# Group-norm attention on eight cores: the fourth chunk of N between the halves of y, xn by half tiles

## The chip, the cores and the metric

The kernel runs on all 8 NeuronCores of one Trainium2 chip. Each core takes 2 of the 16 images and works without any exchange with the others. The metric is the device time in microseconds of the slowest core. Engines are named as in the profile: PE (matmuls), PEld (its weight loads), DVE (vector), ACT (scalar), POOL (GpSimd) and SP (which issues the DMAs).

## The reference

For each image, x is 512 channels by 1024 tokens in fp32. With eight groups of 64 channels:

```python
xg = x.reshape(b, G, c // G, n)
xn = ((xg - mean) * rsqrt(var + EPS)).reshape(b, c, n) * gamma[:, None] + beta[:, None]
q, k, v = (einsum('oc,bcn->bon', w, xn) + bias[:, None] for w, bias in ((wq, bq), (wk, bk), (wv, bv)))
attn = softmax(einsum('bci,bcj->bij', q, k) / sqrt(c), axis=-1)
out = einsum('oc,bcn->bon', wp, einsum('bcj,bij->bci', v, attn)) + bp[:, None]
return x + out
```

## The kernel before, in words

The weights are multiplied together once: M = wk^T wq and N = wv^T wp^T, each 512x512. Per image the kernel then forms y = M xn (8 jobs of one PSUM bank, two halves of 512 tokens by 4 channel tiles), the scores (16 jobs), z = xn^T N (8 jobs) and the weighted sum of z (8 jobs). A job is one bank of 128x512. Its matmuls are 128x128 by 128x512. Every operand is split into a high and a low part (`_hi`, `_lo`), and each product takes three passes: hi by hi, hi by lo, lo by hi. Jobs go round six banks; a job may start only when DVE has emptied the bank of the job six before it (`claim`).

The order on each engine is written out by hand, and semaphores join the engines. At the start:

- SP issues the chunks of w_qk (k = 0 to 3), then those of w_vp between the tiles of x, in one queue.
- ACT makes the high part of each chunk (L392, L396), DVE the low part (L493); the low part of the second w_vp chunk is made by POOL (L225).
- PE runs nine warm-up matmuls on a tile of ones (L287), then M chunk by chunk (L272: hi by hi, then lo by hi and hi by lo), then chunks 0 and 1 of N, the group sums, the rest of N, and then y of the first image (L325).
- DVE takes the channel statistics of x (L518, L520). PE sums them over groups by a matmul with a block matrix of 1/64 (`group_sum`, L266): first the means, then, after four small DVE steps (L533 to L538), the variances. The values are split into high and low parts for it (`split_sum`), two matmuls for each sum.
- POOL raises the variance to the power -1/2 (L229); DVE forms scale and shift (`scale_shift`, L550 to L554). Then DVE normalises tiles 0 and 2 of x (L557) and ACT tiles 1 and 3 (L406), ACT makes `xn_hi` (L410) and DVE `xn_lo` (L493), whole tiles of 128x1024. The first half of y is run with the channel chunk k as its outer loop, so it can begin with the first tile of xn.

At N's end PE has, in this order: hi by hi of chunk 2, the second group sum, hi by hi of chunk 3, the rest of chunk 2 (waits for DVE's low part), the rest of chunk 3 (waits for DVE's low part), then y.

The second image's statistics and group sums run in the first image's shadow: its group sums stand after jobs 0 and 1 of the first image's weighted sum. At the very end the last output tile is done in two pieces, each one multiply (L737) and one add (L741), and is stored piece by piece.

Of the kernel before, what the change touches and what calls it, by code (L numbers as in the profile page):

```python
# [8 lines left out]
def groupnorm_attention(nc, x, w_qk, w_vp, wq_t, wk_t, wp, vectors, bias_rows, out):  # L9
# [6 lines left out]
    P = 128  # L16
# [22 lines left out]
    WARM_UPS = 9  # L39
# [12 lines left out]
    with ctx:  # L52
# [15 lines left out]
        group_mean = sb("group_mean", [P, P], f32r)  # L68
        sum_hi, sum_lo = sb("sum_hi", [P, CT], f32r), sb("sum_lo", [P, CT], f32r)
# [47 lines left out]
        vectors_ready = sem("vectors_ready")  # L117
        qk_hi_ready, qk_lo_ready = sem("qk_hi_ready"), sem("qk_lo_ready")
# [14 lines left out]
        sum_hi_ready, sum_lo_ready = sem("sum_hi_ready"), sem("sum_lo_ready")  # L133
# [7 lines left out]
        DVE_NORMALISES = (0, 2)  # L141
# [90 lines left out]
        def _(pe):  # L232
# [55 lines left out]
            pe.wait_ge(mean_filled, P // GC)  # L288
            for k in range(CT - 1):
# [21 lines left out]
            pe.wait_ge(vp_hi_ready, 4)  # L311
            weight_pass(n_banks, VP, 3, 0)
# [3 lines left out]
            pe.wait_ge(vp_lo_ready, 3)  # L316
            last_chunk(n_banks, VP, (1, 2), n_filled)

            def image(b, more):
# [9 lines left out]
                if b == 0:  # L329
                    for k in range(CT):  # L330
                        pe.wait_ge(m_drained, k + 1)
                        pe.wait_ge(xn_lo_ready, k + 1)
                        for c in range(CT):
                            if k == 0:
                                claim(first + c)
                            y_step(first + c, 0, c, k)
                for n in range(CT if b == 0 else 0, YJ):
                    claim(first + n)
                    for k in range(CT):
                        if n == 0:  # L340
                            pe.wait_ge(xn_lo_ready, CT * b + k + 1)
                        y_step(first + n, n // CT, n % CT, k)
# [46 lines left out]
        def _(act):  # L389
            for k in range(CT):  # L390
                act.wait_ge(qk_loaded[k], 16)
                act.activation(parts_hi[:, QK + k, :], qk_in[:, k, :], ACT.Copy).then_inc(qk_hi_ready, 1)  # L392
# [12 lines left out]
            def normalise(c):  # L405
                act.activation(x_in[:, c, :], x_in[:, c, :], ACT.Identity, bias=x_shift[:, c:c + 1],  # L406
                               scale=x_scale[:, c:c + 1]).then_inc(xn_by_act, 1)

            def split_xn(c):
                act.activation(xn_hi[:, c, :], x_in[:, c, :], ACT.Copy).then_inc(xn_hi_ready, 1)  # L410
# [12 lines left out]

            def image(b, more):
# [48 lines left out]
                if more:  # L473
                    act.wait_ge(norm_step, NORM_STEPS * (b + 2))
                    for c in range(CT):
                        normalise(c)
                        act.wait_ge(xn_by_act, 2 + CT * b + c + 1)
                        split_xn(c)
# [5 lines left out]
        def _(dve):  # L484
# [37 lines left out]
            def split_sum(n, values):  # L522
                dve.tensor_copy(sum_hi[:, :], values).then_inc(sum_hi_ready, 1)
                dve.wait_ge(sum_hi_ready, n)
                low(sum_lo[:, :], values, sum_hi[:, :]).then_inc(sum_lo_ready, 1)

            def channel_means_out(nb):
                dve.wait_ge(mean_ready, CT * (nb + 1))
                split_sum(2 * nb + 1, mean_var[:, :, 0])

            def group_mean_in(nb):
                dve.wait_ge(side_filled, 2 * nb + 1)
                dve.tensor_copy(mean_g[:, :], side[nb][:, 0:CT]).then_inc(norm_step, 1)  # L533
                dve.tensor_tensor(dev[:, :], mean_var[:, :, 0], side[nb][:, 0:CT], ALU.subtract).then_inc(side_drained, 1)
                dve.wait_ge(side_drained, 2 * nb + 1)
                dve.tensor_tensor(sq[:, :], dev[:, :], dev[:, :], ALU.mult).then_inc(norm_step, 1)
                dve.wait_ge(norm_step, NORM_STEPS * nb + 2)
                dve.tensor_tensor(sqv[:, :], sq[:, :], mean_var[:, :, 1], ALU.add).then_inc(norm_step, 1)  # L538
                dve.wait_ge(norm_step, NORM_STEPS * nb + 3)
                split_sum(2 * nb + 2, sqv[:, :])  # L540
# [15 lines left out]
            def normalise(c):  # L556
                dve.tensor_scalar(x_in[:, c, :], x_in[:, c, :], x_scale[:, c:c + 1], x_shift[:, c:c + 1],  # L557
                                  ALU.mult, ALU.add).then_inc(xn_by_dve, 1)

            def split_xn(nb, c):  # L560
                dve.wait_ge(xn_hi_ready, CT * nb + c + 1)
                low(xn_lo[:, c, :], x_in[:, c, :], xn_hi[:, c, :]).then_inc(xn_lo_ready, 1)
# [61 lines left out]
            dve.memset(group_mean[:, :].bitcast(f32), 0.0).then_inc(mean_zeroed, 1)  # L624
            dve.wait_ge(mean_zeroed, 1)
            for g in range(P // GC):
                rows = slice(g * GC, (g + 1) * GC)
                dve.memset(group_mean[rows, rows].bitcast(f32), 1.0 / GC).then_inc(mean_filled, 1)
# [44 lines left out]
            def image(b, more):  # L673
# [57 lines left out]
                def output(n, cols=slice(0, H), drained=None):  # L731
                    w = VJ * b + n
                    outputs = w if drained is None else drained - 1
                    dve.wait_ge(v_filled, w + 1)
                    if outputs > 0:
                        dve.wait_ge(out_ready, outputs)
# [3 lines left out]
                    dve.wait_ge(v_drained, w + 1 if drained is None else drained)  # L740
                    dve.scalar_tensor_tensor(x_res[w % RES][:, cols], turned[:, cols], g_col[:, n % CT:n % CT + 1],  # L741
                                             x_res[w % RES][:, cols], ALU.add, ALU.add).then_inc(out_ready, 1)
# [3 lines left out]
                if b == 0:  # L746
                    bias_products()
                    key_bias_half(0, 0)
# [27 lines left out]
                if more:  # L776
                    channel_means_out(b + 1)
# [39 lines left out]
                if not more:  # L817
                    for n, cols in enumerate(LAST_PIECES):
                        output(VJ - 1, cols, VJ * B + n)
# [35 lines left out]
```

## Time and profile before

| | |
|---|---|
| timed runs | 322.82, 321.68, 322.01 us; median 322.01 |
| profiled execution, its own time | 302.57 us |
| its span, slowest core (core 3) | 300.8 us |
| spans of the eight cores | 298.6 to 300.8 us |
| PE busy | 291.3 us (97%) |
| DVE, ACT, POOL busy | 215.0, 108.1, 5.6 us |
| chain that ended last | PE 93%, DVE 2%, DMA 2%, POOL 1%, ACT 1% |

A span runs from the first to the last instruction of a core; the time also holds what lies around it, 1.8 us here. In a timeline row, merged instructions stand in one line with their count, and the brackets at its end name the idle time of the engine ahead of them and what ended it. Matmuls overlap, so the distance from one start to the next is their pace, and the length of a single one (0.39 us) is not.

### The profile page before, as it was taken

The page shows a single profiled execution, that of the slowest core. Times are in us where ns is not written, and L with a number is a line of the kernel's source. Part 1 is how long each engine was busy: PE and PEld are TensorE (multiplying, and loading weights), DVE is VectorE, ACT ScalarE, POOL GpSimd, SP SyncE. Part 2 cuts the span into 40 slices and gives each one's busy share as a digit, 9 for nine tenths or more (in the row PEclk, how much of TensorE's full clock was granted, in tenths as well). Part 3 has the DMA queues.
Part 4 walks back from the last instruction along what each step waited for, and adds up shares of the span by engine and source line. Part 5 has one row for each costly group of instructions (what it writes and reads, how often), then busy time and mean ns, then how long its engine had stood idle before and what let it go on. Part 6 is the DMA issues. An engine that isn't in the chain of part 4 may idle for free.

```text
span 300.8 us, 3351 instructions; the slowest of 8 cores (298.6 to 300.8 us)
## 1 busy us (share of the span) xinstructions
PE 291.3 (97%) x1265; PEld 238.8 (79%) x1265; DVE 215.0 (71%) x414; ACT 108.1 (36%) x159; POOL 5.6 (2%) x8
## 2 busy tenths in 40 slices
PE   6998899999999999999999999999999999999994
PEld 4885688888888888888888888888888888888882
DVE  2696889998689999997898422122899899962232
ACT  3542743122169454614700122222395357300000
POOL 0014000000000000001000000000000000000000
PEclk9999999999999999999999999999999999999999
DMA  6997224082000000005402510000000000034221
GB/s 172 311 342 224 98 77 139 2 271 77 0 2 1 1 2 0 0 0 139 142 1 84 162 35 0 0 2 0 0 0 2 0 1 3 0 115 142 94 70 70
DMA packets 9232, 20.93 MB, mean 70 GB/s; under 512 B 1024, under 2 KB 1280, under 8 KB 9216
## 3 DMA queue, kind: packets, MB, share of 16 engines
q1 hardware_dynamic: 9216, 20.72, 22.2%
q8 instruction: 10, 0.16, 0.2%
q14 instruction: 6, 0.05, 0.0%
HBM read 16.52 MB, written 4.19 MB: 69 GB/s over the span
## 4 chain that ended last, share of the span: by engine, by line
PE 93%; DVE 2%; DMA 2%; POOL 1%; ACT 1%; issue 0%; DVEq 0%; POOLq 0%
PE bank L379 29%; PE bank L354 29%; PE bank L365 14%; PE bank L325 14%; PE bank L272 6%; DMA score<-w_qk 2%; POOL at_lo L225 1%; POOL rstd L229 1%; DVE at_lo L493 0%; ACT at_hi L392 0%; DVE aux L741 0%; ACT at_hi L396 0%; DVE aux L737 0%; DVE x_in L557 0%; ACT m_hi L401 0%
## 5 line engine op out<-in xcount | busy, mean ns | idle before, releaser
L379 PE MATMUL bank<-at_hi,yz_hi 128*128 128x512 f32 x128 | 50.0, 390 | 0.0
L379 PE MATMUL bank<-at_lo,yz_hi 128*128 128x512 f32 x128 | 49.8, 389 | 0.0
L354 PE MATMUL bank<-xn_hi,yz_hi 128*128 128x512 f32 x128 | 49.8, 389 | 0.0
L354 PE MATMUL bank<-xn_lo,yz_hi 128*128 128x512 f32 x128 | 49.8, 389 | 0.0
L354 PE MATMUL bank<-xn_hi,yz_lo 128*128 128x512 f32 x128 | 49.8, 389 | 0.0
L379 PE MATMUL bank<-at_hi,yz_lo 128*128 128x512 f32 x128 | 49.8, 389 | 0.0
L433 ACT ACTIVATE score<-bank,r_col 128x512 f32<-128x512 f32 x32 | 21.7, 686 | 37.6 <-PE bank L354 25.4
L493 DVE TENSOR_TENSOR at_lo<-score,at_hi 128x512 fp32r<-128x512 f32 (+1 forms) x37 | 27.8, 755 | 7.4 <-ACT at_hi L392 7.4
L438 ACT ACTIVATE score<-score 128x512 f32<-128x512 f32 x32 | 20.1, 627 | 25.9 <-DVE score L712 25.9
L379 PEld LDWEIGHTS bank<-at_hi,yz_lo 128*128 128x128 f32 x128 | 24.0, 188 | 5.0
L354 PEld LDWEIGHTS bank<-xn_lo,yz_hi 128*128 128x128 f32 x128 | 24.0, 188 | 5.0
L354 PEld LDWEIGHTS bank<-xn_hi,yz_lo 128*128 128x128 f32 x128 | 24.0, 188 | 5.0
L379 PEld LDWEIGHTS bank<-at_lo,yz_hi 128*128 128x128 f32 x128 | 24.0, 188 | 5.0
L354 PEld LDWEIGHTS bank<-xn_hi,yz_hi 128*128 128x128 f32 x128 | 24.0, 188 | 4.9
L689 DVE TENSOR_TENSOR bank<-score,bank 128x512 f32<-128x512 f32 x24 | 16.6, 691 | 15.8 <-ACT score L433 15.3
L379 PEld LDWEIGHTS bank<-at_hi,yz_hi 128*128 128x128 f32 x128 | 24.0, 188 | 4.9
L451 ACT ACTIVATE yz_hi<-bank,u_col 128x512 fp32r<-128x512 f32 x16 | 10.7, 691 | 46.6 <-PE bank L325 42.5
L737 DVE TENSOR_TENSOR aux<-bank,aux 128x512 f32<-128x512 f32 (+1 forms) x17 | 11.2, 660 | 20.5 <-PE bank L379 19.9
L325 PE MATMUL bank<-xn_hi,m_hi 128*128 128x512 f32 x64 | 24.9, 389 | 0.0
L325 PE MATMUL bank<-xn_lo,m_hi 128*128 128x512 f32 x64 | 24.9, 389 | 0.0
L325 PE MATMUL bank<-xn_hi,m_lo 128*128 128x512 f32 x64 | 24.9, 389 | 0.0
L365 PE MATMUL bank<-n_hi,xn_hi 128*128 128x512 f32 x64 | 24.9, 389 | 0.0
(85 smaller groups left out, 419.2 us busy)
## 6 DMA issues: line engine op xcount, KB each, us to landing
x_in<-x SPq DMA_DIRECT2D x8, 512.0 KB, 9.7
aux<-x SPq DMA_DIRECT2D x16, 256.0 KB, 3.9
out<-aux SPq DMA_DIRECT2D x15, 256.0 KB, 2.6
score<-w_qk SPq DMA_DIRECT2D x4, 512.0 KB, 7.5
aux<-w_vp SPq DMA_DIRECT2D x3, 512.0 KB, 13.2
score<-wq_t SPq DMA_DIRECT2D x1, 1024.0 KB, 12.6
score<-wk_t SPq DMA_DIRECT2D x1, 1024.0 KB, 6.5
score<-wp SPq DMA_DIRECT2D x1, 1024.0 KB, 6.3
```

What stands on the lines that cost most here:

```text
L225: pool.tensor_tensor(parts_lo[:, VP + 1, :], vp_in[1], parts_hi[:, VP + 1, :].bitcast(f32), ALU.subtract).then_inc(vp_lo_by_pool, 1)
L272: return pe.matmul(banks[t][:, :], l[:, first + k, tile(t)], r[:, first + k, H:2 * H], start=(k == 0 and m == 0), stop=(k == CT - 1 and m ...
L325: last = pe.matmul(acc(job)[:, :], l, r, start=(k == 0 and n == 0), stop=(k == CT - 1 and n == 2))
L354: last = pe.matmul(acc(first + S0 + n)[:, :], l, r, start=(k == 0 and m == 0), stop=(k == CT - 1 and m == 2))
L365: last = pe.matmul(acc(first + Z0 + t)[:, :], l, r, start=(k == 0 and m == 0), stop=(k == CT - 1 and m == 2))
L379: last = pe.matmul(acc(first + V0 + n)[:, :], l, r, start=(k == 0 and m == 0), stop=(k == NT - 1 and m == 2))
L433: act.activation(score[:, n % NT, :], acc(first + S0 + n)[:, :], ACT.Identity, bias=r_col[:, n % NT:n % NT + 1]).then_inc(s_drained, 1)
L438: act.activation(score[:, t, :], score[:, t, :], ACT.Exp, scale=SCALE).then_inc(exp_ready, 1)
L451: act.activation(y_hi[:, c, half(h)], acc(first + n)[:, :], ACT.Identity, bias=u_col[:, c:c + 1]).then_inc(y_hi_ready, 1)
L493: return dve.tensor_tensor(lo, src, hi.bitcast(f32), ALU.subtract)
L689: dve.tensor_tensor(col_max[:, :], score[:, t, :], col_max[:, :], ALU.max).then_inc(max_taken, 1)
L737: dve.tensor_tensor(turned[:, cols], acc(first + V0 + n)[:, cols], row_sum[n // CT][:, cols], ALU.mult).then_inc(v_drained, 1)
```

## The change

- 14 warm-up matmuls instead of 9.
- The high part of w_qk's chunk 0 is made half by ACT and half by DVE (`first_hi_by_dve`).
- The group sums are one fp32 matmul each, and the split of their values (`split_sum`, two DVE steps per sum, two sums per image) is gone.
- In DVE's order the mean's steps now come ahead of `m_in(2)`, and the variance ahead of `m_in(3)`.
- All of N's chunk 3 moves from ahead of y to between the two halves of the first image's y. ACT's and DVE's emptying of N's banks (`n_in`) moves with it, behind the first four banks of y.
- The first image's xn is made in half tiles of 512 tokens: all four tiles of the first half, then the second. DVE normalises tiles 1 and 3 instead of 0 and 2. `vp_lo(3)` follows the low parts of the first half, `u_col` stands ahead of the low parts of the second.
- The last output's two pieces are done as multiply, multiply, add, add instead of multiply, add, multiply, add.

```diff
-    WARM_UPS = 9
+    WARM_UPS = 14
...
             def group_sum(nb, n):
-                pe.wait_ge(sum_lo_ready, 2 * nb + n + 1)
+                if n == 0:
+                    pe.wait_ge(mean_ready, CT * (nb + 1))
+                else:
+                    pe.wait_ge(norm_step, NORM_STEPS * nb + 3)
...
-                for part in (sum_hi, sum_lo):
-                    last = pe.matmul(side[nb][:, 0:CT], group_mean[:, :], part[:, :],
-                                     start=(part is sum_hi), stop=(part is sum_lo))
-                last.then_inc(side_filled, 1)
+                values = mean_var[:, :, 0] if n == 0 else sqv[:, :]
+                pe.matmul(side[nb][:, 0:CT], group_mean[:, :], values, start=True, stop=True).then_inc(side_filled, 1)
...
             group_sum(0, 1)
-            pe.wait_ge(vp_hi_ready, 4)
-            weight_pass(n_banks, VP, 3, 0)
             pe.wait_ge(vp_lo_ready, 2)
             weight_pass(n_banks, VP, 2, 1)
             weight_pass(n_banks, VP, 2, 2)
-            pe.wait_ge(vp_lo_ready, 3)
-            last_chunk(n_banks, VP, (1, 2), n_filled)
...
                             y_step(first + c, 0, c, k)
+                    pe.wait_ge(vp_hi_ready, CT)
+                    pe.wait_ge(vp_lo_ready, 3)
+                    last_chunk(n_banks, VP, (0, 1, 2), n_filled)
...
-            for k in range(CT):
+            act.wait_ge(qk_loaded[0], 16)
+            act.activation(parts_hi[:, QK, 0:H], qk_in[:, 0, 0:H], ACT.Copy).then_inc(qk_hi_ready, 1)
+            for k in range(1, CT):
...
-            for c in range(CT):
-                if c in DVE_NORMALISES:
-                    act.wait_ge(xn_by_dve, DVE_NORMALISES.index(c) + 1)
-                else:
-                    normalise(c)
-                    act.wait_ge(xn_by_act, c // 2 + 1)
-                split_xn(c)
-            for t in range(CT):
+            for h in range(NH):
+                for c in range(CT):
+                    if c in DVE_NORMALISES:
+                        act.wait_ge(xn_by_dve, len(DVE_NORMALISES) * h + DVE_NORMALISES.index(c) + 1)
+                    else:
+                        normalise(c, half(h))
+                        act.wait_ge(xn_by_act, CT // 2 * h + c // 2 + 1)
+                    split_xn(c, half(h))
+            def n_in(t):
...
+                    if b == 0 and n == CT - 1:
+                        for t in range(CT):
+                            n_in(t)
...
+            dve.wait_ge(qk_loaded[0], 16)
+            dve.tensor_copy(parts_hi[:, QK, H:2 * H], qk_in[:, 0, H:2 * H]).then_inc(first_hi_by_dve, 1)
+            dve.wait_ge(first_hi_by_dve, 1)
...
-            channel_means_out(0)
+            dve.wait_ge(mean_ready, CT)
+            group_mean_in(0)
             m_in(2)
-            group_mean_in(0)
+            group_var_in(0)
             m_in(3)
-            group_var_in(0)
             vp_lo(2)
             scale_shift(0)
             dve.wait_ge(norm_step, NORM_STEPS)
-            normalise(DVE_NORMALISES[0])
+            normalise(1, 0)
+            split_first_xn(0, 0)
+            normalise(3, 0)
+            for c in range(1, CT):
+                split_first_xn(c, 0)
             vp_lo(3)
-            split_xn(0, 0)
-            normalise(DVE_NORMALISES[1])
-            for c in range(1, CT):
-                split_xn(0, c)
-            for t in range(CT):
-                n_in(t)
+            normalise(1, 1)
+            normalise(3, 1)
             dve.wait_ge(bias_rows_loaded[1], 16)
             gate(wq_t_loaded, 16)
             weight_times_bias(u_col, wq_t_in, bk_row, range(CT))
+            for c in range(CT):
+                split_first_xn(c, 1)
...
+                    for cols in LAST_PIECES:
+                        scaled(n, cols)
+                    for m, cols in enumerate(LAST_PIECES):
+                        dve.wait_ge(v_drained, w + 1 + m)
+                        added(n, cols)
```

## Rows read from the trace of the kernel before

**Rows 1.** Cores: microseconds from the first to the last instruction, mean granted clock

```profile
core 3: 300.8 us, clock 1.000
...
core 6: 300.0 us, clock 0.999
```

**Rows 2.** The page, part 1: busy time, share of the span and instructions

```profile
PE 291.3 (97%) x1265; PEld 238.8 (79%) x1265; DVE 215.0 (71%) x414; ACT 108.1 (36%) x159; POOL 5.6 (2%) x8
```

**Rows 3.** Timeline, PE, core 3: start us, length us, what, [idle before, releaser]

```profile
1.46 4.21 PE L287 MATMUL bank<-xn_lo 128*128 128x512 f32 x9 [1.46 <-DVE xn_lo L623]
6.89 2.05 PE L272 MATMUL bank<-at_hi 128*128 128x512 f32 x4 [1.23 <-ACT at_hi L392]
...
10.44 1.19 PE L272 MATMUL bank<-at_lo,at_hi 128*128 128x512 f32 x4
...
19.65 1.07 PE L272 MATMUL bank<-at_hi 128*128 128x512 f32 x4
...
23.99 1.20 PE L272 MATMUL bank<-at_hi,at_lo 128*128 128x512 f32 x4 [0.55 <-POOL at_lo L225]
...
25.94 0.17 PE L266 MATMUL bank<-sum_hi,group_mean 128*128 128x4 f32 x1
...
27.33 0.27 PE L266 MATMUL bank<-sum_hi,group_mean 128*128 128x4 f32 x1
...
29.13 1.19 PE L272 MATMUL bank<-at_hi,at_lo 128*128 128x512 f32 x4 [0.37 <-DVE at_lo L493]
...
32.65 0.50 PE L272 MATMUL bank<-at_hi,at_lo 128*128 128x512 f32 x1 [1.41 <-DVE at_lo L493]
...
34.59 0.39 PE L325 MATMUL bank<-xn_hi,m_hi 128*128 128x512 f32 x1
```

**Rows 4.** Chain that ended last, core 3: start us, length us, what

```profile
34.75 21.76 PE bank L325 x96
```

**Rows 5.** Timeline, PE, core 0, first matmuls

```profile
1.45 3.67 PE L287 MATMUL bank<-xn_lo 128*128 128x512 f32 x9 [1.45 <-DVE xn_lo L623]
5.46 1.18 PE L272 MATMUL bank<-at_hi 128*128 128x512 f32 x4 [0.34 <-ACT at_hi L392]
```

**Rows 6.** Timeline, ACT, core 6, second chunk of w_vp

```profile
19.46 1.06 ACT L396 ACTIVATE at_hi<-aux 128x1024 fp32r<-128x1024 f32 x1 [0.72 <-DMA aux<-w_vp]
```

**Rows 7.** Timeline, PE, core 6

```profile
23.10 1.19 PE L272 MATMUL bank<-at_hi,at_lo 128*128 128x512 f32 x4 [1.33 <-POOL at_lo L225]
...
33.74 0.39 PE L325 MATMUL bank<-xn_hi,m_hi 128*128 128x512 f32 x1
```

**Rows 8.** Timeline, DVE, core 3, statistics to first xn_lo

```profile
23.13 0.21 DVE L520 BATCH_NORM_AGGREGATE mean_var<-stats 128x2 f32<-128x12 f32 x1
...
26.25 0.16 DVE L533 COPY mean_g<-bank 128x4 f32<-128x4 f32 x1 [1.49 <-PE bank L266]
...
26.91 0.17 DVE L523 CAST sum_hi<-sqv 128x4 fp32r<-128x4 f32 x1
...
27.19 0.68 DVE L493 TENSOR_TENSOR m_lo<-bank,m_hi 128x512 fp32r<-128x512 f32 x1
27.79 0.15 DVE L544 TENSOR_SCALAR var_g<-bank 128x4 f32<-128x4 f32 x1
...
30.65 0.81 DVE L557 TENSOR_SCALAR x_in<-x_in,x_scale,x_shift 128x1024 f32<-128x1024 f32 x1
...
32.65 1.23 DVE L493 TENSOR_TENSOR xn_lo<-x_in,xn_hi 128x1024 fp32r<-128x1024 f32 x1
```

**Rows 9.** Timeline, ACT, core 3

```profile
32.52 1.23 ACT L406 ACTIVATE x_in<-x_in,x_shift,x_scale 128x1024 f32<-128x1024 f32 x1
...
44.16 2.43 ACT L451 ACTIVATE yz_hi<-bank,u_col 128x512 fp32r<-128x512 f32 x4 [4.18 <-DVE u_col L566]
```

**Rows 10.** Timeline, DVE, core 3, the last output

```profile
296.40 0.42 DVE L737 TENSOR_TENSOR aux<-bank,aux 128x256 f32<-128x256 f32 x1 [3.90 <-PE bank L379]
...
298.05 0.48 DVE L741 SCALAR_TENSOR_TENSOR aux<-aux,g_col 128x256 f32<-128x256 f32 x1
```

More of the change, by code:

```diff
@@ L140, in groupnorm_attention @@
         LAST_PIECES = [slice(0, H // 2), slice(H // 2, H)]
-        DVE_NORMALISES = (0, 2)
+        DVE_NORMALISES = (1, 3)
+        FIRST_XN, ACT_FIRST = NH * CT, NH * (CT - len(DVE_NORMALISES))
         block = ctx.enter_context(nc.Block())
@@ L288, in _ @@
             pe.wait_ge(mean_filled, P // GC)
+            pe.wait_ge(first_hi_by_dve, 1)
             for k in range(CT - 1):
@@ L340, in image @@
                         if n == 0:
-                            pe.wait_ge(xn_lo_ready, CT * b + k + 1)
+                            pe.wait_ge(xn_lo_ready, FIRST_XN + CT * (b - 1) + k + 1)
+                        elif b == 0 and n == CT:
+                            pe.wait_ge(xn_lo_ready, CT + k + 1)
                         y_step(first + n, n // CT, n % CT, k)
@@ L403, in _, with normalise, split_xn @@
                 vp_hi(k)
[L405 to L406 removed]
+            def normalise(c, cols=slice(0, N)):
+                act.activation(x_in[:, c, cols], x_in[:, c, cols], ACT.Identity, bias=x_shift[:, c:c + 1],
                                scale=x_scale[:, c:c + 1]).then_inc(xn_by_act, 1)
[L409 to L410 removed]
+            def split_xn(c, cols=slice(0, N)):
+                act.activation(xn_hi[:, c, cols], x_in[:, c, cols], ACT.Copy).then_inc(xn_hi_ready, 1)
             act.wait_ge(norm_step, NORM_STEPS)
[L413 to L420 removed]
+            for h in range(NH):
[7 more added lines that the diff above has]
+            def n_in(t):
                 act.wait_ge(n_filled, t + 1)
@@ L554, in scale_shift, with normalise, split_first_xn @@
                 dve.tensor_tensor(x_shift[:, :], beta, ms[:, :], ALU.subtract).then_inc(norm_step, 1)
-            def normalise(c):
-                dve.tensor_scalar(x_in[:, c, :], x_in[:, c, :], x_scale[:, c:c + 1], x_shift[:, c:c + 1],
+            def normalise(c, h):
+                dve.tensor_scalar(x_in[:, c, half(h)], x_in[:, c, half(h)], x_scale[:, c:c + 1], x_shift[:, c:c + 1],
                                   ALU.mult, ALU.add).then_inc(xn_by_dve, 1)
+            def split_first_xn(c, h):
+                dve.wait_ge(xn_hi_ready, CT * h + c + 1)
+                low(xn_lo[:, c, half(h)], x_in[:, c, half(h)], xn_hi[:, c, half(h)]).then_inc(xn_lo_ready, 1)
             def split_xn(nb, c):
-                dve.wait_ge(xn_hi_ready, CT * nb + c + 1)
+                dve.wait_ge(xn_hi_ready, FIRST_XN + CT * (nb - 1) + c + 1)
                 low(xn_lo[:, c, :], x_in[:, c, :], xn_hi[:, c, :]).then_inc(xn_lo_ready, 1)
@@ L627, in _ @@
                 rows = slice(g * GC, (g + 1) * GC)
-                dve.memset(group_mean[rows, rows].bitcast(f32), 1.0 / GC).then_inc(mean_filled, 1)
+                dve.memset(group_mean[rows, rows], 1.0 / GC).then_inc(mean_filled, 1)
+            dve.wait_ge(qk_loaded[0], 16)
+            dve.tensor_copy(parts_hi[:, QK, H:2 * H], qk_in[:, 0, H:2 * H]).then_inc(first_hi_by_dve, 1)
+            dve.wait_ge(first_hi_by_dve, 1)
             for k in range(CT):
@@ L729, in z_in, with scaled, added, output @@
                     low(z_lo[:, t, :], acc(first + Z0 + t)[:, :], z_hi[:, t, :]).then_inc(z_drained, 1)
[L731 to L736, printed above, removed]
+                def scaled(n, cols=slice(0, H)):
                     dve.tensor_tensor(turned[:, cols], acc(first + V0 + n)[:, cols], row_sum[n // CT][:, cols],
                                       ALU.mult).then_inc(v_drained, 1)
-                    dve.wait_ge(res_loaded[w % RES], 16 * (w // RES + 1))
-                    dve.wait_ge(v_drained, w + 1 if drained is None else drained)
-                    dve.scalar_tensor_tensor(x_res[w % RES][:, cols], turned[:, cols], g_col[:, n % CT:n % CT + 1],
-                                             x_res[w % RES][:, cols], ALU.add, ALU.add).then_inc(out_ready, 1)
+                def added(n, cols=slice(0, H)):
+                    res = x_res[(VJ * b + n) % RES][:, cols]
+                    dve.scalar_tensor_tensor(res, turned[:, cols], g_col[:, n % CT:n % CT + 1], res,
+                                             ALU.add, ALU.add).then_inc(out_ready, 1)
+                def output(n):
+                    w = VJ * b + n
+                    dve.wait_ge(v_filled, w + 1)
+                    if w > 0:
+                        dve.wait_ge(out_ready, w)
+                    scaled(n)
+                    dve.wait_ge(res_loaded[w % RES], 16 * (w // RES + 1))
+                    dve.wait_ge(v_drained, w + 1)
+                    added(n)
+                def last_output(n):
+                    w = VJ * b + n
+                    dve.wait_ge(res_loaded[w % RES], 16 * (w // RES + 1))
+                    dve.wait_ge(out_ready, w)
+                    dve.wait_ge(v_filled, w + 1)
+                    for cols in LAST_PIECES:
[3 more added lines that the diff above has]
+                        added(n, cols)
                 for n in range(CT):
@@ L746, in image @@
                 if b == 0:
+                    for t in range(CT):
+                        n_in(t)
                     bias_products()
@@ L775, in image @@
                 at_low(0, NT - 1)
-                if more:
-                    channel_means_out(b + 1)
                 for t in range(NT - 3, NT):
@@ L817, in image @@
                 if not more:
-                    for n, cols in enumerate(LAST_PIECES):
-                        output(VJ - 1, cols, VJ * B + n)
+                    last_output(VJ - 1)
             for b in range(B):
```

18 lines of the change are left out of this document (4 added, 14 removed).

## The prediction

> **What bounds the kernel now.** I read the cores first: the slowest is core 3, and the spread between cores is over a microsecond (300.8 against 300.0 on core 6) [rows 1]. The page then shows PE busy for 97% of the span [rows 2], so only PE's idle or slow stretches can give anything back. PE's timeline shows where they lie: all ahead of 34.59, and one at the end. On core 3 PE waits 1.23 us for the first chunk of w_qk, 0.55 us for POOL, 0.37 and 1.41 us for DVE's low parts of w_vp [rows 3]. From y on there is no gap: 96 matmuls take 21.76 us, 0.2267 us each [rows 4].
>
> There is also a slow stretch. From 6.89 to 10.44 eight matmuls start 0.444 us apart, and from 10.44 to 19.65 forty take 9.21 us, 0.230 each [rows 3]. The granted clock reads 1.000 all the same [rows 1]; the paces have the ratio of TensorE's two levels, 1.2 and 2.4 GHz, so I take the pace as the evidence. Core 0 was faster already inside its nine warm-ups (3.67 us against 4.21), and its first four real matmuls took 1.18 us against 2.05 [rows 3, 5]. Core 3 is slowest because the pause after its warm-ups came before the higher level did.
>
> After y's start everything is PE at full pace, so one number decides each core: when the second half of y starts. On core 3 that is 34.59 + 48 x 0.2267 = 45.47, and 255.3 us follow it; on core 6 33.74 + 10.88 = 44.62, and 255.4 follow [rows 1, 3, 4, 7]. The same remainder on both lets me work in differences.
>
> **The change part by part.** *Warm-ups.* The ninth ends at 5.67. Five more, at 0.23 to 0.444 us, end between 6.8 and 7.9; I take 7.4, between the two because the pause that core 3 had is gone and the higher level should come within them. M then runs 48 x 0.230 = 11.0 us and ends at 18.4, not 19.65: 1.2 us earlier on core 3. If the level came as late after M's start as before (3.55 us), eight matmuls would go at 0.444, forty at 0.230, and M would end at 7.5 + 3.55 + 9.2 = 20.2, 0.6 later than now. The shared making of chunk 0's high part lies beside the warm-ups and is worth nothing on its own; without that cover it would be half of an ACT copy.
>
> *From M to the group sums.* What follows M on PE waits for POOL's low part, which waits for ACT, which stands behind M's four banks. Call S the start of the first group sum. On core 3 S is 25.94, 6.29 after M [rows 3], so it becomes about 24.7. On core 6 ACT waited for the transfer of w_vp's second chunk until 19.46 [rows 6]: there nothing moves, and S stays 23.10 + (25.94 - 23.99) = 25.05 [rows 3, 7]. DVE's statistics end at 23.34 [rows 8], ahead of both.
>
> *From S to y.* Before, y starts at S + 8.65 (core 3) or S + 8.69 (core 6) [rows 3, 7], and its second half at S + 8.65 + 10.88 = S + 19.53. The new order, in steps after S: DVE has the mean at 0.31 and `sqv` at 0.97 [rows 8]. PE meanwhile runs one pass of chunk 2 (4 x 0.2267) and starts the second sum at about 1.1 instead of 1.39 (27.33), because the split steps at 26.91 and after are gone [rows 3, 8]. Its result is there at 1.41; `m_in(2)`, 0.68 us long, now lies ahead of it on DVE, so the variance step starts at 1.6, not 1.85 [rows 8]. From there to the first normalisation I keep 30.65 - 27.79 = 2.86 (POOL's power, scale and shift) [rows 8]: 4.46. Then half tiles: ACT's normalisation is 1.23 us for a whole tile, 0.61 to 0.8 for half (a fixed part remains; I take 0.8); ACT's copy 0.61 to 0.69, from four bank-sized ones in 2.43; DVE's subtraction 0.68 against 1.23 whole [rows 8, 9]; three handovers 0.1. So y starts at S + 6.7, 1.95 earlier than before.
>
> But PE no longer has N's chunk 3 to fill the wait. Twelve matmuls that stood ahead of y now stand inside it: the second half starts at S + 6.7 + 60 x 0.2267 = S + 20.3. That is **0.77 us later** than S + 19.53. Between S and y PE now idles for two stretches, about 2 us before DVE's low part of chunk 2 (ready at S + 3.55: `m_in(3)` 0.6 and 1.2 us after the variance step) and 1.3 us before y.
>
> *Moved behind y's start.* The first half of xn: after the first low part DVE has a half normalisation and three low parts, some 2.5 us, against 2.72 us that each k of y takes, so y does not starve. Then `vp_lo(3)`, two half normalisations, `u_col` and four low parts, about 9.5 us more than the 6.6 at y's start, done near S + 16; the second half of y wants them at S + 20.3. The doubled count of xn operations therefore costs nothing; that cover gone, it would be some 0.1 us an operation. ACT waits for `u_col` until about S + 13.6; the first bank of y is full at S + 15.5. SP's next load waits for `vp_lo(3)` too: 2 to 3 us later than before, with `bias_products` still 4 us behind its landing. The tightest new wait is PE's claim of bank 4: the first bank of N is full at S + 18.3, ACT's copy follows y's fourth bank (0.61 a copy, [rows 9]), DVE's subtraction 0.68, done at S + 19.8; y's second half is queued behind it and comes at S + 20.3. Half a microsecond of slack, costed at nothing; at worst, if ACT is one copy late, 0.2 us.
>
> *fp32 group sums.* No row shows an fp32 matmul. The pair it replaces takes 0.31 us from its start to DVE's first read [rows 3, 8]. I take the same; bounds: 0.1 less, or twice as much, 0.31 more for each of four sums. The Trainium skill ("FP8 and Floating Point Precision", TensorE Precision Notes) says that true fp32 makes four passes through the array; if the pair's two became four, the sums would be worth +1.2 us. With four columns the passes themselves are short, which is why I do not take it.
>
> *The last output.* Four operations run from 296.40 to 298.53, 2.13 us, though the longer ones are 0.48 and the shorter 0.42 (1.80 together) [rows 10]: the rest is a result waiting for its own engine. Interleaved, the waits go, and neighbours overlap by the 0.08 that `m_lo` shows (0.68 long, next start after 0.60 [rows 8]): about 1.6 us. I take 0.45 saved, bounds 0.3 and 0.55; the first store goes 0.2 later, but the last one ends the span.
>
> **Sum.** Core 3: second half of y at 24.7 + 20.3 = 45.0, then 255.3: 300.3. Core 6: 25.05 + 20.3 = 45.35, then 255.4: 300.75. Core 6 becomes the slowest; less 0.45 gives 300.3, against 300.8: **-0.5 us**, so the profiled 302.57 would be 302.1. The timed median, 322.01, is 19.4 us above that execution, and no row shows where these are; by the ratio (1.064) the change is -0.55, by a fixed addition -0.5. I forecast **321.5**, 0.2% down. Of this kernel about 0.3%, 0.97 us, can be told from no change.
>
> **The rivals.**
> - *Faster: the late clock set the time, and no late transfer replaces it.* If w_vp's second chunk comes on time everywhere, the slowest core has S near 24.4, and with the short bounds (0.61 for the half normalisation) y's second half at S + 20.1 = 44.5; 44.5 + 255.3 - 0.45 = 299.4, so -1.4 us, and 320.5. For it: core 3's slow eight matmuls cost 8 x 0.214 = 1.7 us on a single accident of timing. Against it: core 6 is late for another reason that the change does not touch.
> - *Slower: PE's new idle puts the clock back.* Two gaps of 2 and 1.3 us with 1.8 us of matmuls between replace 0.37 and 1.41. If they drop the level for a stretch like 6.89 to 10.44, y's first eight matmuls run at 0.444: +1.7, and -0.5 + 1.7 = +1.2 us, 323.3. It decides from the point at which the level falls at all. Against it: after 1.41 us of idle the next matmuls came at full pace [rows 3]. The Trainium skill ("TensorE: Matmul & The Clock Gate", HAM oscillation) describes waits between bursts of matmuls throttling PE anew; no row here shows it after a gap of that length.
> - *The fp32 sums take twice as long:* two on the path from S, two in PE's stream: +1.2, so +0.7 us in all, 322.7.
>
> **How the numbers follow.** Forecast 0.48 (own range 320.9 to 322.2), faster rival 0.28, slower rival 0.14, dear sums 0.10. Of the forecast's case a little, 0.01, is below 321.04; of the dear sums 0.01 is above 322.98. So faster 0.29, same 0.56, slower 0.15. The range reaches to the faster rival and short of the slower: 320.3 to 323.0.
>
> **What would show it.** Right: cores that begin M near 7.4 at 0.23 a matmul; y starting 6.7 after the first group sum, its second half 20.3 after; two PE gaps of 2 and 1.3 us waiting for DVE; four DVE operations at the end within 1.7 us. Wrong: a matmul pace of 0.44 in y, a gap ahead of y's fifth bank, L266 rows of over half a microsecond, or a slowest core that no longer waits for w_vp.

## The result, and the profile after

The changed kernel's median is **322.85 us** (322.30 to 323.49, 11 executions). The kernel before, beside it, has 321.54 us: nine executions from 321.3 to 322.8 (median 321.65), two at 302.7 and 302.8. The ratio given, 1.066 (95% interval 1.0641 to 1.0678), sets the changed kernel against those two faster ones, so it is not what the change does at equal clock, which the experiments have to show. The forecast was 321.5, 0.2% down; the time went up.

The page of the changed kernel (busy us, then the granted clock in 40 slices), and two of its cores:

```profile
PE 312.3 (97%) x1270; PEld 257.6 (80%) x1270; DVE 215.4 (67%) x413; ACT 109.9 (34%) x165; POOL 4.7 (1%) x8
...
PEclk9986888888888888888888999999999999999999
```

```profile
core 2: 320.5 us, clock 0.901
core 3: 319.7 us, clock 0.902
```

[rows 1] had 1.000 on core 3; now every core has about 0.90. Three stretches of core 2 (length, busy time of PE, PEld, DVE, ACT, POOL, then the granted clock, DMA share, GB/s):

```profile
8.00:12.00 4.00, 4.00 (x19) 3.31 (x18) 1.75 (x2) 1.58 (x2) 0.00 (x0) 1.00 0.94 291
16.00:172.00 156.00, 153.40 (x583) 127.01 (x583) 123.58 (x248) 64.19 (x95) 4.40 (x3) 0.81 0.24 71
176.00:220.00 44.00, 44.00 (x196) 36.44 (x195) 15.29 (x25) 8.28 (x12) 0.00 (x0) 1.00 0.21 48
```

PE is busy in all three, and the clock is 1.00, then 0.81 for some 160 us, then 1.00 again. At 0.81 a matmul follows the last by 0.2626 us instead of 0.2267 [rows 4]; the chain of waits of core 2 has 96 matmuls in 25.21 us, where [rows 4] has 21.76. Worked out from these paces, 160 us of matmuls lose 160 x (1 - 0.2267/0.2626) = 21.9 us. That is the 20 us. PE's timeline on core 3, against [rows 3]:

```profile
1.46 5.31 PE L289 MATMUL bank<-xn_lo 128*128 128x512 f32 x14 [1.46 <-DVE xn_lo L626]
6.60 1.07 PE L274 MATMUL bank<-at_hi 128*128 128x512 f32 x4
...
24.64 0.31 PE L270 MATMUL bank<-mean_var,group_mean 128*128 128x4 f32 x2
...
28.26 1.45 PE L274 MATMUL bank<-at_hi,at_lo 128*128 128x512 f32 x4 [1.98 <-DVE at_lo L503]
29.50 1.91 PE L274 MATMUL bank<-at_lo,at_hi 128*128 128x512 f32 x4
31.21 0.63 PE L324 MATMUL bank<-xn_hi,m_hi 128*128 128x512 f32 x1
...
32.84 0.43 PE L324 MATMUL bank<-xn_lo,m_hi 128*128 128x512 f32 x1
...
47.54 0.43 PE L324 MATMUL bank<-xn_hi,m_hi 128*128 128x512 f32 x1
```

Three things are to be seen. The 14 warm-ups end at 6.8, M follows without a pause and runs at full pace: that step went as forecast. The wait for DVE's low part is 1.98 us, as forecast. But after it the matmuls from 29.50 on and y's first from 31.21 are 0.43 us apart, then 0.263. The granted clock of core 3 says why: 0.81 through the wait, 0.50 (1.2 GHz) from 30 to 32 us, and 0.81 again from 33. It fell after the wait, and came back only to the lowered level. The second half of y starts 47.54 - 24.64 = 22.9 us after the first group sum, where 20.3 was forecast (at full clock).

The last output on core 2, against [rows 10]: four operations in 1.54 us, where they took 2.13.

```profile
316.57 0.76 DVE L740 TENSOR_TENSOR aux<-bank,aux 128x256 f32<-128x256 f32 x2 [3.99 <-PE bank L383]
317.24 0.87 DVE L745 SCALAR_TENSOR_TENSOR aux<-aux,g_col 128x256 f32<-128x256 f32 x2
```

### The profile page after: what moved, and what is told of

It is laid out like the page before. It is cut to its first block, busy times and chain, and to the rows that moved or that the text cites. A ratio compares the mean times of both kernels' runs of the same rounds, so it can differ in the third digit from the quotient of the medians.

```text
span 320.5 us, 3366 instructions; the slowest of 8 cores (319.5 to 320.5 us)
## 1 busy us (share of the span) xinstructions
PE 312.3 (97%) x1270; PEld 257.6 (80%) x1270; DVE 215.4 (67%) x413; ACT 109.9 (34%) x165; POOL 4.7 (1%) x8
## 4 chain that ended last, share of the span: by engine, by line
PE 90%; DMA 4%; SPq 1%; DVE 1%; POOL 1%; ACT 0%; issue 0%; DVEq 0%; POOLq 0%
PE bank L358 29%; PE bank L383 29%; PE bank L369 15%; PE bank L324 15%; DMA aux<-w_vp 4%; PE bank L274 3%; POOL at_lo L226 1%; SPq L155 1%; SPq L161 0%; DVE m_lo L503 0%; DVE at_lo L503 0%; ACT at_hi L402 0%; DVE aux L740 0%; SPq L158 0%; PE bank L270 0%
## 5 line engine op out<-in xcount | busy, mean ns | idle before, releaser
L358 PE MATMUL bank<-xn_hi,yz_hi 128*128 128x512 f32 x128 | 52.6, 411 | 0.0
L358 PE MATMUL bank<-xn_hi,yz_lo 128*128 128x512 f32 x128 | 52.6, 411 | 0.0
L358 PE MATMUL bank<-xn_lo,yz_hi 128*128 128x512 f32 x128 | 52.6, 411 | 0.0
L383 PE MATMUL bank<-at_hi,yz_hi 128*128 128x512 f32 x128 | 52.0, 407 | 0.0
L383 PE MATMUL bank<-at_lo,yz_hi 128*128 128x512 f32 x128 | 51.8, 405 | 0.0
L383 PE MATMUL bank<-at_hi,yz_lo 128*128 128x512 f32 x128 | 51.8, 405 | 0.0
L440 ACT ACTIVATE score<-bank,r_col 128x512 f32<-128x512 f32 x32 | 21.9, 685 | 42.4 <-PE bank L358 33.0
L358 PEld LDWEIGHTS bank<-xn_hi,yz_hi 128*128 128x128 f32 x128 | 26.0, 203 | 5.4
L358 PEld LDWEIGHTS bank<-xn_lo,yz_hi 128*128 128x128 f32 x128 | 26.0, 203 | 5.4
L369 PE MATMUL bank<-n_hi,xn_lo 128*128 128x512 f32 x64 | 26.3, 411 | 0.0
L369 PE MATMUL bank<-n_lo,xn_hi 128*128 128x512 f32 x64 | 26.3, 411 | 0.0
```

Source lines behind the costliest of these rows:

```text
L358: last = pe.matmul(acc(first + S0 + n)[:, :], l, r, start=(k == 0 and m == 0), stop=(k == CT - 1 and m == 2))
L369: last = pe.matmul(acc(first + Z0 + t)[:, :], l, r, start=(k == 0 and m == 0), stop=(k == CT - 1 and m == 2))
L383: last = pe.matmul(acc(first + V0 + n)[:, :], l, r, start=(k == 0 and m == 0), stop=(k == NT - 1 and m == 2))
L440: act.activation(score[:, n % NT, :], acc(first + S0 + n)[:, :], ACT.Identity, bias=r_col[:, n % NT:n % NT + 1]).then_inc(s_drained, 1)
```

## The experiments

The runs come in four groups, each on a chip of its own (A to D below) with the kernel before beside it; the recorded expectations call such a group a call. Each run lists every core's span and granted clock. The cores went down in pairs (0-1, 2-3, 4-5, 6-7): both cores of a pair near 0.90, or neither. The cores of the kernel before with 14 warm-ups (chip A) show it; core 2 and core 3 stayed up, on the same die as core 0 and core 1:

```profile
core 0: 321.5 us, clock 0.907
core 1: 321.3 us, clock 0.907
core 2: 298.9 us, clock 1.000
core 3: 300.6 us, clock 1.000
```

I call such a pair held. A held pair ends some 20 us later, so one of four is enough to make a time of 321 to 324. "Unheld" below are the cores of the other pairs; an execution in which no pair is held is called free. "Early pass", "idle filled" and "best order" are versions of the changed kernel that are explained further down.

| chip, kernel | pairs held | mean span, unheld cores | median time of the free executions (how many) |
|---|---|---|---|
| A before (two sets) | 31 of 172 | 299.35 | 302.6 (20) |
| A before, 14 warm-ups | 16 of 28 | 299.31 | none |
| A after, 9 warm-ups | 2 of 48 | 299.73 | 302.45 (11) |
| A after, early pass | 4 of 48 | 299.16 | 301.58 (8) |
| B before | 25 of 116 | 299.53 | 302.62 (10) |
| B after | 19 of 24 | 299.83 | none |
| B after, early pass, 9 warm-ups | 11 of 52 | 299.10 | 301.89 (4) |
| B before, 5 warm-ups | 4 of 48 | 300.36 | 303.34 (9) |
| B before, last output alone | 10 of 56 | 299.18 | 302.29 (6) |
| C before | 19 of 104 | 299.90 | 303.12 (8) |
| C after | 10 of 56 | 300.25 | 303.01 (6) |
| C after, 9 warm-ups | 0 of 48 | 300.22 | 302.98 (12) |
| C after, early pass | 4 of 36 | 299.52 | 302.01 (5) |
| C before, 14 warm-ups | 13 of 32 | 299.71 | none |
| D before | 15 of 80 | 299.66 | 302.89 (9) |
| D after, idle filled | 0 of 36 | 299.47 | 301.79 (9) |
| D best order, 9 warm-ups | 4 of 48 | 298.55 | 301.29 (10) |
| D best order, 14 warm-ups | 3 of 24 | 298.65 | 300.91 (4) |
| D before, 20 warm-ups | 10 of 24 | 300.39 | none |

**The kernel before, again.**

> The kernel before, unchanged, to see its trace and its cores' granted clocks in more executions. Theory P (place): both kernels mostly run with the granted clock held down, here as in the trace of after (mean 0.90, matmuls 0.263 us apart between about 13 and 174 us); like for like the kernel before takes 321.3 to 321.9 us, about 1.2 less than after, and from the first group sum to the second half of y it takes 21.3 us where after takes 22.2 to 22.9. Theory W (warm-ups): the lowered clock is the change's doing; the kernel before runs at 1.00 in most executions, near 302.7 us.

Half of its executions, 7 of 14, have no held pair and lie near 302.5; the other half lie near 323. So the hold is not the change's doing, and the 19.4 us that the prediction left standing between the profiled execution and the median were holds: a held execution takes just so much longer, though none of the first three timed runs was traced. From the first group sum to y's second half its unheld cores take 19.54 us. Both theories missed here: neither "mostly held" nor "mostly free".

**Warm-ups, each way.**

```diff
-    WARM_UPS = 9
+    WARM_UPS = 14
```

> The kernel before with 14 warm-ups and nothing else. Theory P: M ends earlier on the cores that came late, 0.2 to 1.2 us, but only the slowest counts: 321.0 to 321.7, as often with the clock held down as before. Theory W: no execution near 302.7 is left, and the time is that of after, 322.5 to 323.

> The changed kernel with nine warm-ups again. Theory P: no faster than after, 322.6 to 323.6, since the longer way from the group sums to y stays. Theory W: back to the kernel before, 321.6, with some executions near 302.7.

> The kernel before with 5 warm-ups instead of 9. Theory R: cores begin M later at full pace and further apart, so fewer pairs are held than of the kernel before in the same call (under 15%); unheld, the slowest core is 0 to 1 us later, 302.6 to 303.6. Theory C: the same share as the kernel before.

> The kernel before with 20 warm-ups. Theory W: the share of held pairs goes on rising with the warm-ups (8% with 5, 18 to 22% with 9, 41 to 57% with 14): 50 to 100%. Theory V: it is not the number; 14 happened to fit, and 20 are at 20% again. On unheld cores M begins near 8.8 everywhere: 302.5 to 303.5.

No execution of the kernel before with 14 warm-ups was free: 16 of 28 pairs held against 31 of 172 with nine (chip A). Five warm-ups: 4 of 48 against 25 of 116 (chip B). Twenty: 10 of 24 against 15 of 80 (chip D), more than with nine; the 14 had 57% on chip A and 41% on chip C, so no further rise is shown. The changed kernel with nine had 2 of 48 on chip A. On unheld cores 14 warm-ups do what they were priced for: the slowest unheld core of an execution of the kernel before ends at 299.87 in the mean against 300.58 (chip A), 300.61 against 301.16 (chip C).

**The same on one chip.**

> The changed kernel, unchanged, beside the kernel before on one chip, with every core's granted clock. Theory R: what the change moved in the median is the rate at which a pair of cores is held at the lower granted clock for some 160 us (20 us each time); the longer warm-ups raise it, so of the pairs here well over the 18% of the kernel before are held, 40 to 100%, and the cores that are not held end at 299.7 on average, the slowest near 300.6 (302.4 as a time). Theory C: the rate belongs to the chip and the moment, not to the kernel; both kernels then show the same share of held pairs in this call, and like for like the time is 302.4 to 302.7 against 302.6, or 0.9 to 1.3 more where both are held.

> The changed kernel beside its nine-warm-up version, its early-pass version and the kernel before with 14 warm-ups, all on one chip. Theory W: the hold of a pair at the lower granted clock is set off in M, 5 to 8 us after M began at full pace, and 14 warm-ups make it likely because every core then begins M at full pace within about 1.5 us; so this kernel, the early-pass version and the kernel before with 14 warm-ups are held alike, well above the kernel before. Here: 60 to 100% of pairs. Theory Y: the hold depends on what comes after M too (group sums, the pause ahead of y), and versions that are the same up to 25 us differ.

> The changed kernel with nine warm-ups. Theory W: back to the share of the kernel before or below, 0 to 25% of pairs; on unheld cores 302.4 as a time, so the median falls by up to 20 us on the changed kernel. Theory Y: high, like the changed kernel.

> The changed kernel with the first pass of N's chunk 3 back in the idle stretch, 14 warm-ups. It is the same as the changed kernel up to the second group sum. Theory W: held as often as the changed kernel in this call. Theory Y: held much less (it had 4 of 48 pairs on the other chip). On unheld cores 0.9 less than the changed kernel either way.

> The kernel before with 14 warm-ups alone. Theory W: 50 to 100% of pairs held, against some 20% of the kernel before. Theory Y: nearer to the kernel before.

The chip matters: the changed kernel had 19 of 24 pairs held on chip B and 10 of 56 on chip C, there no more than the kernel before (19 of 104). Theory W's 60 to 100% missed. On chip C, 14 warm-ups against nine go one way in both kernels: 13 of 32 against 19 of 104, and 10 of 56 against 0 of 48. But the warm-ups are not all: with 14 in both, the early pass was held far less than the kernel before, 4 of 48 against 16 of 28 (chip A) and 4 of 36 against 13 of 32 (chip C), and the version with the idle filled had 0 of 36 (chip D). So theory W's "held alike" is wrong. Whether what comes after M decides, as theory Y has it, stays open: the early pass (4 of 36) and the changed kernel (10 of 56) are too close to tell. The hold begins at two places. In the changed kernel it is in M, from 10.6 to 15.5 us in the 14 held cores traced; on core 4 of chip C:

```profile
12.00:168.00 156.00, 154.01 (x586) 127.84 (x585) 123.23 (x245) 66.15 (x97) 4.41 (x3) 0.81 0.29 79
...
176.00:220.00 44.00, 44.00 (x196) 36.44 (x195) 15.14 (x24) 8.28 (x12) 0.00 (x0) 1.00 0.21 48
```

In the kernel before with 14 warm-ups it is some 3 us into y (all 10 held cores traced); on core 4 of chip C y starts at 33.38 and the clock goes down at 36:

```profile
32.00:36.00 4.00, 4.00 (x19) 3.29 (x18) 3.71 (x4) 3.94 (x5) 0.00 (x0) 1.00 0.82 196
...
40.00:192.00 152.00, 152.00 (x582) 126.42 (x582) 115.12 (x232) 49.81 (x74) 1.01 (x1) 0.81 0.22 53
```

Chip C's free executions answer the forecast itself: 303.01 against 303.12, 0.1 us less, where 0.5 was forecast. With six executions against eight, spread over 1.2 and 2 us, this cannot be told from no change; in the mean of the unheld cores the changed kernel is 0.35 us longer. Three cores of one execution of the changed kernel:

```profile
core 0: 300.5 us, clock 1.000
...
core 2: 300.8 us, clock 0.991
...
core 4: 320.2 us, clock 0.902
```

PE on core 0 (clock 1.000), then on core 2 (0.991):

```profile
25.13 0.28 PE L270 MATMUL bank<-mean_var,group_mean 128*128 128x4 f32 x2
...
28.60 1.19 PE L274 MATMUL bank<-at_hi,at_lo 128*128 128x512 f32 x4 [2.02 <-DVE at_lo L503]
29.63 1.08 PE L274 MATMUL bank<-at_lo,at_hi 128*128 128x512 f32 x4
31.35 0.47 PE L324 MATMUL bank<-xn_hi,m_hi 128*128 128x512 f32 x1 [0.64 <-issue]
31.66 0.40 PE L324 MATMUL bank<-xn_lo,m_hi 128*128 128x512 f32 x1
```

```profile
28.53 1.67 PE L274 MATMUL bank<-at_hi,at_lo 128*128 128x512 f32 x4 [2.02 <-DVE at_lo L503]
30.00 1.91 PE L274 MATMUL bank<-at_lo,at_hi 128*128 128x512 f32 x4
31.71 0.63 PE L324 MATMUL bank<-xn_hi,m_hi 128*128 128x512 f32 x1
...
32.52 0.39 PE L324 MATMUL bank<-xn_hi,m_lo 128*128 128x512 f32 x1
```

The wait of 2.02 us is the same. On core 0 the matmuls after it run at full pace, four in 1.03 us; on core 2 the four from 30.00 take 1.71 us and y's first three are 0.4 us apart. The granted clock says so (core 2):

```profile
12.00:28.00 16.00, 13.45 (x57) 9.98 (x56) 12.83 (x25) 7.95 (x10) 3.40 (x2) 1.00 0.97 329
28.00:32.00 4.00, 3.47 (x9) 2.75 (x10) 2.93 (x8) 2.96 (x5) 0.00 (x0) 0.63 0.03 9
32.00:48.00 16.00, 16.00 (x71) 13.18 (x71) 14.52 (x29) 9.76 (x16) 0.00 (x0) 0.99 0.50 148
```

That is 0.63 in the mean of four microseconds. In single microseconds the clock reads 1.00 through PE's idle and until 29, when PE has been at work again for half a microsecond, then 0.50 (1.2 GHz) until 32. In this run 55 unheld cores had a mean clock of 0.987 to 0.994 and a mean span of 300.60; 37 had more, and 299.72. Why the clock fell on some cores and not on others after the same wait is not shown. In the early-pass version, where PE waits 1 us at most, all 64 unheld cores had more than 0.995.

**N's first pass back in the idle stretch.**

```diff
             group_sum(0, 1)
+            pe.wait_ge(vp_hi_ready, CT)
+            weight_pass(n_banks, VP, 3, 0)
             pe.wait_ge(vp_lo_ready, 2)
...
-                    last_chunk(n_banks, VP, (0, 1, 2), n_filled)
+                    last_chunk(n_banks, VP, (1, 2), n_filled)
```

> The changed kernel with only the first pass of N's chunk 3 (hi by hi, four matmuls) put back where PE now idles 1.98 us ahead of chunk 2's low part; the other eight stay between the halves of y. Theory P: the four matmuls lie inside the idle stretch, so y's second half comes 4 x 0.263 = 1.05 us earlier: 321.7 to 321.9. Theory W: no effect, 322.85.

> The changed kernel with nine warm-ups and with the first pass of N's chunk 3 put back into PE's idle stretch. Theory R: few pairs held (the nine-warm-up version had 2 of 48), and on unheld cores 0.9 less than the changed kernel: 301.5 to 301.9 as a time. Theory C: as many pairs held as of the other kernels of this call.

Free executions: 301.58 against 302.6, 302.01 against 303.12, and with nine warm-ups 301.89 against 302.62: 0.7 to 1.1 less than the kernel before. In the medians of chips A and C it is 21 us less (301.82 against 322.92, 302.16 against 323.32), which is the share of holds. Nine warm-ups did not keep this version free: 11 of 52 pairs held, as many as of the kernel before (25 of 116). Theory P's 1.05 us did not come: y's second half starts 19.54 after the first group sum instead of 19.92. PE (core 4 of chip A) now meets the wait that the prediction called the tightest, N's first bank ahead of y's fifth, since only eight matmuls lie before it:

```profile
43.34 0.39 PE L274 MATMUL bank<-at_lo,at_hi 128*128 128x512 f32 x1
44.09 0.50 PE L326 MATMUL bank<-xn_hi,m_hi 128*128 128x512 f32 x1 [0.35 <-DVE n_lo L504]
```

**The idle filled with matmuls without use.**

```diff
             group_sum(0, 1)
+            pe.wait_ge(m_drained, 2)
+            for n in range(7):
+                pe.matmul(m_banks[1][:, :], parts_hi[:, QK, 0:P], parts_hi[:, QK, H:2 * H], start=True, stop=True)
             pe.wait_ge(vp_lo_ready, 2)
```

> The changed kernel with seven matmuls of 0.227 us without use put into PE's idle 1.98 us ahead of N's chunk 2; their result is overwritten by y. Theory I: it is the idle that lets TensorE's clock fall from 2.4 to 1.2 GHz before y on more than half of the unheld cores (55 of 92 with a mean granted clock of 0.986 to 0.995). Then no unheld core is left under 0.995, every one has its second half of y 19.9 us after the first group sum, and the mean of the unheld cores comes down by 0.5, to 0.2 below the kernel before instead of 0.35 above it. Theory N: the fall comes from something else (half tiles, the order); nothing changes. No work is saved here in either.

PE on core 2 (chip D):

```profile
24.75 0.28 PE L270 MATMUL bank<-mean_var,group_mean 128*128 128x4 f32 x2
...
26.06 1.87 PE L316 MATMUL bank<-at_hi 128*128 128x512 f32 x7
28.21 1.19 PE L274 MATMUL bank<-at_hi,at_lo 128*128 128x512 f32 x4 [0.28 <-DVE at_lo L506]
...
30.96 0.47 PE L327 MATMUL bank<-xn_hi,m_hi 128*128 128x512 f32 x1 [0.64 <-issue]
```

No work is saved, and it is faster: all 72 cores keep over 0.995, and their mean is 0.19 below the kernel before, where the changed kernel was 0.30 and 0.35 above it on chips B and C. The time is 301.79 against 302.89. Theory I holds: the idle itself lets the clock fall. The changed kernel was not run on chip D; on every chip where it ran, with 14 or nine warm-ups, about half of the unheld cores or more have a mean clock of 0.995 or less (47 of 92, 6 of 10, 55 of 92, 57 of 96), against at most 11 of 170 of the kernel before beside them.

**The last output alone.**

> The kernel before with only the last output reordered (multiply, multiply, add, add). The prediction's price: 0.45 us saved, 302.15 against 302.6 on unheld cores, mean span 298.9 against 299.35. Theories R and C both: the share of held pairs is that of the kernel before.

302.29 against 302.62 in the free executions, and 299.18 against 299.53 in the mean of the unheld cores: 0.33 saved.

**A better order.** Beside the early pass, N's remaining eight matmuls go ahead of y's last k, and ACT and DVE empty N's banks ahead of y's (not printed here).

```diff
...
-                    last_chunk(n_banks, VP, (0, 1, 2), n_filled)
+                        if k == CT - 2:
+                            pe.wait_ge(vp_lo_ready, 3)
+                            last_chunk(n_banks, VP, (1, 2), n_filled)
...
```

> The changed kernel with the first pass of N's chunk 3 in the idle stretch, its other eight matmuls ahead of the last chunk k of y's first half (so that N's banks are emptied before y's, and y's fifth bank no longer waits for one), and nine warm-ups. Second half of y at S + 18.9 where the kernel before has 19.54 and the early-pass version 19.54 with a wait of 0.35: on unheld cores 1.0 less than the kernel before in the mean, 301.4 to 301.7 as a time. Theory W: few pairs held, 0 to 25%.

> The same with 14 warm-ups. On unheld cores 0.3 to 0.6 less than with nine as a time, since fewer cores reach the higher clock late: 301.0 to 301.3. Theory W: more pairs held than with nine.

y in the chain of waits of the version with 14 warm-ups (core 0; between its pieces lie N's eight matmuls, and the wait ahead of y's fifth bank is gone), and PE's row of its page:

```profile
31.14 8.42 PE bank L326 x36
...
41.38 13.60 PE bank L326 x60
```

```profile
PE 291.2 (97%) x1270; PEld 238.6 (80%) x1270; DVE 213.9 (71%) x413; ACT 109.2 (37%) x165; POOL 4.7 (2%) x8
```

y's second half now starts 19.02 us after the first group sum. Free executions take 300.91 us with 14 warm-ups (four of them) and 301.29 with nine, against 302.89: 0.65% and 0.5% less. Holds came in both, 3 of 24 pairs and 4 of 48.

## Why the prediction was wrong, by its steps

- **The sum against the median: failed.** The prediction called 19.4 us unexplained and carried them over to the changed kernel, by a ratio or as a fixed addition, so its forecast took the granted clock to be the same in both. They are holds of core pairs at a granted clock of 0.81, a matter of chance in each execution. In the result the kernel before was free in two executions of 11; the changed kernel had 43 of 44 pairs held and no free execution, which is the 6.6%. That 14 warm-ups raise the odds is shown for the kernel before on chips A and C, and for the changed kernel on chip C; that they did it on the chip of the result is not.
- **The medians, held against held: the sum does not reach them.** Both medians, 321.54 and 322.85, are of held executions, so the odds do not explain these 1.3 us. The sum was worked out from rows at a granted clock of 1.00. In the trace of the changed kernel y's second half starts 22.2 us after S on the two cores on which the clock did not fall after the wait, and 22.75 to 22.9 on the six others. By this estimate some 0.6 us of it is the next step; the rest stays open, as said below.
- **PE's new idle, priced at its own time only: failed.** The clock's fall was the slower rival, given 0.14, and it came on more than half of the unheld cores of chip C. The 1.41 us gap without a fall [rows 3] was taken as evidence against; a gap of 2 us is another case. The rival's price was 1.7 us. Measured, y's second half came 0.5 to 1.4 us later than on the cores that kept the clock, and the two groups of cores on chip C lie 0.9 apart in the mean; part of the slow matmuls lay inside the wait for xn. The Trainium skill ("TensorE: Matmul & The Clock Gate", HAM oscillation) describes waits between bursts of matmuls that throttle PE anew; the trace agrees, with 0.63 between 28 and 32 us after a wait of 2.02 us.
- **From S to y: the mechanism right, the size too large.** Forecast 20.3 to y's second half, where the kernel before has 19.54. Where the clock kept, it is 19.92 on most cores; where it fell, 20.4 to 21.3. So the loss of 0.77 us was 0.4 without the fall and 0.8 to 1.8 with it. The 0.4 that were forecast too much lie in POOL's power and what follows. DVE's variance step starts at 25.42 here, 1.53 after S (1.6 forecast), but the first normalisation follows 2.38 later, where 2.86 was kept from [rows 8] (nine warm-ups, core 0, S = 23.89; DVE, then POOL):

```profile
24.28 0.16 DVE L534 COPY mean_g<-bank 128x4 f32<-128x4 f32 x1 [1.20 <-PE bank L270]
...
25.42 0.15 DVE L543 TENSOR_SCALAR var_g<-bank 128x4 f32<-128x4 f32 x1
...
27.80 0.55 DVE L556 TENSOR_SCALAR x_in<-x_in,x_scale,x_shift 128x512 f32<-128x512 f32 x1
```

```profile
25.65 1.01 POOL L230 TENSOR_TENSOR rstd<-var_g,half_neg 128x4 f32<-128x4 f32 x1 [3.76 <-DVE var_g L543]
```

  The kernel before, core 3 (DVE, then POOL):

```profile
27.86 1.21 DVE L493 TENSOR_TENSOR at_lo<-aux,at_hi 128x1024 fp32r<-128x1024 f32 x1
```

```profile
28.02 1.92 POOL L229 TENSOR_TENSOR rstd<-var_g,half_neg 128x4 f32<-128x4 f32 x1 [4.09 <-DVE var_g L544]
137.18 1.01 POOL L229 TENSOR_TENSOR rstd<-var_g,half_neg 128x4 f32<-128x4 f32 x1 [107.23 <-DVE var_g L544]
```

  The kernel before takes both times: 1.92 us for the first image, where POOL begins 0.16 after DVE's `at_lo`, and 1.01 for the second, where DVE works on banks. All 56 traced cores of its versions have 1.92 or 1.93 for the first image. All 88 of the changed kernel's versions have 1.01; there the new order has DVE at `m_lo`, which reads a bank, when POOL begins. So the 2.86 that the prediction kept went with the old order. That DVE's operation is the cause was not tried by itself.
- **The warm-ups: right for the time of a core, silent on the holds.** M began at full pace between 6.1 and 7.6; the slowest unheld core of the kernel before gained 0.55 to 0.7 by them. In the changed kernel they gained nothing on chip C: its slowest unheld core is 301.16 with 14 and 301.21 with nine; the fall after the wait comes with both, and its share in this was not separated.
- **The late transfer: right.** On chip C ACT waited on core 6 for w_vp's second chunk until 20.13, and S is 25.72 there, the latest of the unheld cores of that trace; core 6 of the first trace had 25.05. The faster rival did not come.
- **fp32 group sums: near.** Each shows as two PE instructions of 0.28 us together; DVE reads 24.28 - 23.89 = 0.39 us after the start, where the pair took 0.31. The rival's doubling did not come.
- **The last output:** 0.45 forecast; 0.59 on DVE, 0.33 in the time.

At equal clock and without holds the sum was -0.5 and the measurement -0.1, which the spread does not tell from nothing. What stays open is the rest of the 1.2 us between the held executions on the chip of the result (322.85 against 321.65). No trace of the kernel before with nine warm-ups at the lower clock exists on any chip, and between held cores (mean clock near 0.90) the sign changed with the chip (320.6 against 319.2 on chip B, 320.2 against 321.7 on chip C). The place where the hold begins may be the reason. Holds begun in y cost 22.1 us (321.4 against 299.3, 14 warm-ups, chip A), near the 21.9 worked out above; holds begun in M lie over the waits ahead of y as well and cost 20.0 to 20.8 (changed kernel, chips C and B). On chip B the kernel before paid 19.7, on chip C 21.8, but where its holds began was not traced. Open too is what sets a hold off, and why the changed kernel was held so often on two chips and not on a third.

## What to carry to other kernels

When the timed median lies several per cent above the profiled execution and that one shows a granted clock of 1.00, there may be a second mode, as here; list every core's clock before a change of 0.2% is priced. A filler taken out of a wait has two prices, its own time elsewhere and the clock that PE loses while idle: put four useful matmuls there, or even useless ones. More warm-ups help the core that is late; in the kernel before they also raised the odds of a hold, so count held pairs before and after as well as the time.

## What the runs showed of the hardware

- The lowered level is 0.81 and comes for a pair of cores at a time, for 159 to 162 us on the 28 held cores traced, while PE stays busy; it costs some 20 to 22 us. A few pairs in untraced executions were held for longer or shorter, by their mean clocks of 0.81 to 0.86, with spans of 330 to 345 us, and of 0.91 to 0.94, with 310 to 320 us. The Trainium skill ("TensorE: Matmul & The Clock Gate", Part 1) tells of a limiter at 13/16 of the clock, which is this 0.81, and has it take a whole die for as long as the load lasts; here it came by pairs of cores, with the other pair of the die at 1.00, and it ended while PE was fully busy.
- At 0.81 the matmuls of y come 16% further apart, 0.2626 us against 0.2267.
- An idle of 2 us let PE's clock fall to 1.2 GHz for some 3 us on about half of the cores; an idle of 1 us in the same place did so on at most one core of 152.
- Seven matmuls without use in that idle brought the mean of the unheld cores from 0.35 above the kernel before (chip C) to 0.19 below it (chip D).
